# Two 2048-token attentions taken in steps of 512 queries, with four key blocks in the column tiles of the V product and the partial sums added on GpSimd

**Profile.** One profiled execution on the slowest core, in us unless ns is written; L12 is line 12 of the kernel. 1 busy time (PEld: TensorE's weight loads), 2 busy tenths in 40 slices (PEclk: granted clock), 3 DMA queues, 4 the chain that ended last, 5 costly groups with the idle time before them and its releaser, 6 DMA issues. The chain is left out here.

```text
span 2088.9 us, 42262 instructions
## 1 busy us (share of the span) xinstructions
PE 1853.9 (89%) x12264; PEld 807.0 (39%) x12264; DVE 1468.4 (70%) x2946; ACT 1224.6 (59%) x2949; POOL 316.6 (15%) x366
## 2 busy tenths in 40 slices
PE   3799999999999999689977899665799999999888
PEld 1122222222222222346654566442234444344446
DVE  5888888888888885267755677646677877777232
ACT  2067676676766768457752777422466666666440
POOL 2000000000000000155532555400000000000010
PEclk9599999999999999879998999886899999999965
DMA  3311000000000000301100001005110000000100
GB/s 112 103 79 61 0 0 0 0 0 0 0 0 0 0 0 1 135 19 24 28 20 3 22 23 28 14 13 153 76 79 8 0 0 0 0 0 1 35 0 21
DMA packets 31605, 55.56 MB, mean 27 GB/s; under 512 B 13286, under 2 KB 16856, under 8 KB 31032
## 3 DMA queue, kind: packets, MB, share of 16 engines
q1 hardware_dynamic: 26732, 47.69, 6.9%
q10 hardware_dynamic: 1740, 6.69, 1.4%
q0 software_dynamic: 3072, 0.40, 0.1%
HBM read 35.75 MB, written 9.44 MB: 22 GB/s over the span
## 5 line engine op out<-in xcount | busy, mean ns | idle before, releaser
L376 ACT ACTIVATE mix_probs<-mix_ps_exp 128x512 f32<-128x512 f32 (+3 forms) x1952 | 859.5, 516 | 471.1 <-PE mix_ps_exp L304 368.0
L389 DVE TENSOR_REDUCE mix_part_max<-mix_ps_max 128x1 f32<-128x512 f32 (+3 forms) x1664 | 989.2, 652 | 203.1 <-PE mix_ps_max L284 116.2
L284 PE MATMUL mix_ps_max<-mix_KS,mix_QS 96*128 (+2 forms) x1664 | 628.6, 386 | 74.8 <-SPq L236 31.9
L304 PE MATMUL mix_ps_exp<-mix_QS,mix_KS 99*128 (+4 forms) x1952 | 603.4, 341 | 1.2 <-ACT mix_probs L376 0.8
L322 PE MATMUL mix_ps_out<-mix_probs,mix_v_head 128*32 128x512 f32 (+3 forms) x3904 | 463.0, 521 | 0.6 <-ACT mix_probs L376 0.5
L304 PEld LDWEIGHTS mix_ps_exp<-mix_QS,mix_KS 99*128 (+1 forms) x1952 | 178.1, 98 | 458.1 <-issue 255.4
L284 PEld LDWEIGHTS mix_ps_max<-mix_KS,mix_QS 96*128 (+1 forms) x1664 | 163.2, 98 | 296.8 <-DVE mix_part_max L389 126.6
L258 POOL DMA_DIRECT2D mix_QS<-mix_m_parts x96 | 47.0, 490 | 962.8 <-DVE mix_m_parts L407 959.6
L1059 ACT ACTIVATE local_probs<-local_ps_s,local_neg_max,local_inv_norm_q 128x128 f32<-128x128 f32 x256 | 113.3, 462 | 71.3 <-DVE local_neg_max L1126 71.3
L322 PEld LDWEIGHTS mix_ps_out<-mix_probs,mix_v_head 128*32 128x32 f32 x3904 | 79.9, 108 | 157.7 <-ACT mix_probs L376 123.8
L1093 DVE TENSOR_TENSOR local_straight_k<-local_ps_k,local_cos 128x512 f32<-128x512 f32 x32 | 22.1, 691 | 94.3 <-ACT local_squares_k L1019 94.3
(11 more groups left out here) (189 smaller groups left out, 1793.5 us busy)
## 6 DMA issues: line engine op xcount, KB each, us to landing
mix_QS<-q_parts SPq DMA_DIRECT2D x96, 96.0 KB
mix_KS<-k_parts SPq DMA_DIRECT2D x96, 96.0 KB
local_v_shift<-local_v SPq DMA_DIRECT2D x62, 128.0 KB, 2.2
q_parts<-proj_parts SPq DMA_DIRECT2D x6, 512.0 KB, 2.6
k_parts<-proj_parts SPq DMA_DIRECT2D x6, 512.0 KB, 2.6
mix_QS<-in_fill ACTq DMA_DIRECT2D x2, 1440.0 KB
mix_KS<-in_fill ACTq DMA_DIRECT2D x2, 1440.0 KB
mix_QS<-mix_m_parts POOLq DMA_DIRECT2D x96, 4.0 KB, 1.6
```

Of the source, the lines that this page charges most:

```text
L284: mm = nc.tensor.matmul(out[:, a:a + m], QS[0:MROW, bass.ds(h * T + i * P, P)], KS[0:MROW, bass.ds(h * T + (key0 + a), m)], start=True, st ...
L304: mm = nc.tensor.matmul(out[:, 0:n].rearrange("k (j p) -> k j p", p=P), KS[0:KROWS, bass.ds(h * T + kb * P, P)], queries[:, c, first:TPC, ...
L376: nc.scalar.activation(probs[:, pslot_of[b], c, first * P:CH], ps_exp[slot_of[u]][:, 0:(TPC - first) * P], ACT.Exp, scale=SCALE).then_inc( ...
L389: nc.vector.tensor_reduce(part_max[:, i, half:half + 1], ps_max[mslot_of[k]][:, 0:n], AX.X, ALU.max).then_inc(max_taken, 1)
```

**Timings so far.**

- median of 3 runs: 2088.29 us (2086.39 to 2090.24)
- profiled execution, span: 2088.9 us, mean granted TensorE clock 0.926
- PE busy: 1853.9 us, 89%
- DVE busy: 1468.4 us, 70%
- ACT busy: 1224.6 us, 59%
- POOL busy: 316.6 us, 15%
- window 400 to 600 us (mix0): PE 195.74, DVE 174.24, ACT 139.22, POOL 7.30 us busy of 200
- window 1500 to 1600 us (mix1): PE 97.30, DVE 78.72, ACT 67.08, POOL 6.73 us busy of 100

**Computes.**

```python
xn = _layernorm(x, axis=-1)
s = _L0_attn_ref(xn, ...)            # 16 heads: softmax(q k^T / sqrt(8)) v, then w_proj
g = _silu(_L0_ffn_ref(xn, ...))      # two layers of local attention and feed-forward
x = x + s * g
xn = _layernorm(x, axis=-1)
s = _L1_attn_ref(xn, ...)            # 16 heads, causal: softmax(q k^T / sqrt(8) + bias) v, then w_out
g = _silu(_L1_ffn_ref(xn, ...))      # shared and routed experts
x = x + s * g
```

**Change tried.** Both attentions are unrolled, and run in 64 steps of 512 consecutive queries (16 heads of 4 steps) instead of 16 heads. Maxima are folded, split and loaded per step: GpSimd splits them into columns (128 x 4), TensorE turns the three parts with one matmul, ScalarE copies them out of PSUM, and the DMAs move to SyncE's queue. Max tiles run ahead of the units by a set share of a head (LEAD), and the turn is issued eight tiles or units after the last tile of its step (TURN_LAG). One V product takes four key blocks of the same queries in the four column tiles; at the end of a step ScalarE saves the bank, and GpSimd adds the four partial sums in four operations. In the causal attention a head has 40 units and 10 V products instead of 58 and 16. Q and K rows live in three rotating stacks instead of one for every head, without the padding rows.

```diff
+KROWS = ROWS + PARTS
...
 def attention_units(causal):
...
+    return [(h * NC + c, kb, max(0, kb - c * TPC) if causal else 0)
+            for h in range(H) for c in range(NC) for kb in range((c + 1) * TPC if causal else NT)]
+def max_tiles(causal):
+    tiles = []
+    for h in range(H):
...
+            for j in range(TPC):
+                keys = (c * TPC + j + 1) * P if causal else T
+                for part, key0 in enumerate(range(0, keys, CH)):
+                    tiles.append((h * NC + c, j, part, key0, min(CH, keys - key0)))
...
+STACKS = 3
+PV_LAG = 4
+TURN_LAG = 8
+LEAD = (0.375, 0.62)
+def max_plan(units, mtiles, causal):
+    unit_work = np.array([(TPC - first) * P + CH for _, _, first in units], float)
+    tile_work = np.array([n + 80 for _, _, _, _, n in mtiles], float)
+    unit_at = (np.cumsum(unit_work) - unit_work) / unit_work.sum() * H
+    tile_end = np.cumsum(tile_work) / tile_work.sum() * H
+    plan, k, items, turns = [], 0, 0, []
+    for u, (g, _, _) in enumerate(units):
+        now = []
+        while k < len(mtiles) and (tile_end[k] <= unit_at[u] + LEAD[causal] or mtiles[k][0] <= g):
+            now.append(k)
+            items, k = items + 1, k + 1
+            if k == len(mtiles) or mtiles[k][0] != mtiles[k - 1][0]:
+                turns.append((mtiles[k - 1][0], items + TURN_LAG))
+            if turns and items >= turns[0][1]:
+                now.append(-1 - turns.pop(0)[0])
+        while turns and (items >= turns[0][1] or turns[0][0] <= g):
+            now.append(-1 - turns.pop(0)[0])
+        items += 1
+        plan.append(now)
+    return plan
...
+    plan = max_plan(units, mtiles, causal)
+    NU, NG, STEPS = len(units), len(units) // TPC, H * NC
...
+    def groups_after(u):
+        if u == NU - 1:
+            return [NG - 2, NG - 1]
+        return [(u - 3 - PV_LAG) // TPC] if u % TPC == 3 and u >= 3 + PV_LAG else []
+    def ends_step(b):
+        return b * TPC + TPC == units_before[units[b * TPC][0] + 1]
...
+        QS, KS = sb("QS", [P, STACKS, T], BF16), sb("KS", [P, STACKS, T], BF16)
+        v_head = sb("v_head", [P, 2, NT, VW], F32)
...
+        outs = sb("outs", [P, 2, CH], F32)
...
         @block.sync
...
+            def load_max(g):
+                h, c = divmod(g, NC)
+                sp.wait_ge(exp_taken, turn_at[g] + 1)
+                for part in range(PARTS):
+                    sp.dma_start(QS[ROWS + part:ROWS + part + 1, h % STACKS, c * CH:(c + 1) * CH].rearrange(
+                        "o (j p) -> o j p", p=P), m_rows[part * TPC:(part + 1) * TPC, g % 2, :]).then_inc(m_loaded[g % 2], 16)
+            load_rows(0)
+            sp.dma_start(KS[ROWS:KROWS, :, :], mem.ones[0:PARTS, :].unsqueeze(1).broadcast_to(
+                [PARTS, STACKS, T])).then_inc(ones_set, 16)
+            load_rows(1)
+            for g in range(STEPS):
+                load_max(g)
+                h, c = divmod(g, NC)
+                if c == NC - 2 and h + 2 < H:
+                    if h >= 1:
+                        sp.wait_ge(exp_scores, unit_at[units_before[h * NC] - 1] + 1)
+                    load_rows(h + 2)
...
         @block.gpsimd
...
+            def stage_v(h):
+                if h >= 2:
+                    pool.wait_ge(out_folded, (h - 1) * NC)
+                nc.gpsimd.tensor_copy(v_head[:, h % 2, :, 0:HD],
+                                      mem.v_tok[:, :, h * HD:(h + 1) * HD]).then_inc(v_staged, 1)
+            def split_max(g, folds):
+                s = g % 2
+                if folds:
+                    pool.wait_ge(out_folded, folds)
+                pool.wait_ge(max_folded, g + 1)
+                if g >= 2:
+                    pool.wait_ge(exp_scores, turn_at[g - 2] + 1)
...
+                nc.gpsimd.tensor_copy(m_cols[:, s, 0, :], neg_max[:, s, :]).then_inc(m_split, 1)
+                pool.wait_ge(m_split, 4 * g + 1)
+                nc.gpsimd.tensor_tensor(m_rest[:, :], neg_max[:, s, :], m_cols[:, s, 0, :],
+                                        ALU.subtract).then_inc(m_split, 1)
+                pool.wait_ge(m_split, 4 * g + 2)
+                nc.gpsimd.tensor_copy(m_cols[:, s, 1, :], m_rest[:, :]).then_inc(m_split, 1)
+                pool.wait_ge(m_split, 4 * g + 3)
+                nc.gpsimd.tensor_tensor(m_cols[:, s, 2, :], m_rest[:, :], m_cols[:, s, 1, :],
+                                        ALU.subtract).then_inc(m_split, 1)
+            def fold_out(g, splits):
+                h, c = divmod(g, NC)
+                pool.wait_ge(out_taken, g + 1)
+                pool.wait_ge(m_split, 4 * splits)
+                pool.wait_ge(v_staged, min(H, g // NC + 2))
...
+                    pool.wait_ge(out_folded, g)
+                nc.gpsimd.tensor_copy(lower[0:64, :], outs[64:128, g % 2, :]).then_inc(halved, 1)
+                pool.wait_ge(halved, 3 * g + 1)
+                nc.gpsimd.tensor_tensor(halves[:, :], outs[0:64, g % 2, :], lower[:, :], ALU.add).then_inc(halved, 1)
+                pool.wait_ge(halved, 3 * g + 2)
+                nc.gpsimd.tensor_copy(lower[0:VW, :], halves[VW:2 * VW, :]).then_inc(halved, 1)
+                pool.wait_ge(halved, 3 * g + 3)
+                nc.gpsimd.tensor_tensor(mem.heads_out[VW * c:VW * (c + 1), h * CH:(h + 1) * CH],
+                                        halves[0:VW, :], lower[0:VW, :], ALU.add).then_inc(out_folded, 1)
...
+            stage_v(0)
+            stage_v(1)
+            splits = 0
+            for u in range(NU):
+                for k in plan[u]:
+                    if k >= 0 and k + 1 == tiles_before[mtiles[k][0] + 1]:
+                        split_max(splits, sum(ends_step(b) for v in range(u) for b in groups_after(v)))
+                        splits += 1
+                for b in groups_after(u):
+                    if ends_step(b):
+                        g = units[b * TPC][0]
+                        fold_out(g, splits)
+                        if g % NC == NC - 1 and g // NC + 2 < H:
+                            stage_v(g // NC + 2)
...
         @block.tensor
...
+            def max_tile(k):
+                g, j, part, key0, n = mtiles[k]
+                h, c = divmod(g, NC)
+                s, i = h % STACKS, c * TPC + j
+                if k == tiles_before[h * NC]:
+                    pe.wait_ge(loads[s], n_load * (h // STACKS + 1))
+                if k >= MAX_SLOTS:
+                    pe.wait_ge(max_taken, k - MAX_SLOTS + 1)
+                out = ps_max[k % MAX_SLOTS]
...
+                mm = nc.tensor.matmul(out[:, 0:n], QS[0:ROWS, s, i * P:(i + 1) * P], KS[0:ROWS, s, key0:key0 + n],
+                                      start=True, stop=not masked)
...
+            def exp_bank(at):
+                if at >= EXP_SLOTS:
+                    pe.wait_ge(exp_taken, at - EXP_SLOTS + 1)
+                return ps_exp[at % EXP_SLOTS]
+            def transpose_max(g):
+                out = exp_bank(turn_at[g])
+                pe.wait_ge(m_split, 4 * g + 4)
+                nc.tensor.matmul(out[0:PARTS * TPC, 0:P], m_cols[:, g % 2, :, :].rearrange("p n j -> p (n j)"),
+                                 mem.ident_bf[:, :], start=True, stop=True).then_inc(exp_scores, 1)
+            def exp_unit(u):
+                g, kb, first = units[u]
+                h, c = divmod(g, NC)
+                s = h % STACKS
+                if u == units_before[g]:
+                    pe.wait_ge(m_loaded[g % 2], n_m * (g // 2 + 1))
+                out, n = exp_bank(unit_at[u]), (TPC - first) * P
...
+                mm = nc.tensor.matmul(out[:, 0:n], KS[0:KROWS, s, kb * P:(kb + 1) * P],
+                                      QS[0:KROWS, s, c * CH + first * P:(c + 1) * CH], start=True, stop=not masked)
...
+            def pv(b):
+                four = range(b * TPC, (b + 1) * TPC)
+                g = units[b * TPC][0]
+                h = g // NC
+                opens = four[0] == units_before[g]
+                pe.wait_ge(exp_taken, unit_at[four[-1]] + 1)
+                if opens:
...
+                        pe.wait_ge(out_taken, g)
+                    if units[four[-1]][2]:
+                        for j in range(1, TPC):
+                            nc.tensor.matmul(ps_out[VW * j:VW * (j + 1), :], none[:, :],
+                                             mem.ident_bf[:, :].unsqueeze(1).broadcast_to([P, TPC, P]),
+                                             start=True, stop=False, skip_group_check=True)
+                for j, u in enumerate(four):
+                    _, kb, first = units[u]
+                    cleared = opens and units[four[-1]][2] and j > 0
+                    mm = nc.tensor.matmul(ps_out[VW * j:VW * (j + 1), first * P:CH], v_head[:, h % 2, kb, :],
+                                          probs[:, b % PROB_SLOTS, j, first * P:CH],
+                                          start=opens and not cleared, stop=ends_step(b), skip_group_check=True)
...
+            for u in range(NU):
+                for k in plan[u]:
```

(234 more changed lines are left out.)

71 lines of the change are left out of this document (20 added, 51 removed).

**Forecast.** The prediction took TensorE as the bound in both attentions (98% and 97% busy). From 2088 us it took 48 for edges and causal shapes and added 27 for turns, last folds and waits: 2067 us, range 2015 to 2140.

**Effect.** New time over old: 1.0228, so slower.

The changed kernel takes 2138.11 us (median of 4 runs, 2131.11 to 2141.21) against 2088.77 us before: 1.0228 times the time, 95% interval 1.021 to 1.0246. It is slower by 49 us. The profiled execution, the fastest of the four, spans 2129.3 us, 40 us over that of the kernel before, at a mean granted clock of 0.918 (before 0.926).

What follows compares the result with a forecast made beforehand.

Steps and rivals of the forecast that it cites:

- strongest counter-case: GpSimd's chain outlasts the slack; TensorE waits at turn or load in 128 steps, 0.7 us each: 2140 us; slower 0.33.
- the term for waits: Waits behind GpSimd's fold, split, turn, copy and load: met in mix0, now and then missed in mix1, 10 us in all.
- the slack: Lead allowed before TensorE needs the maxima: eight items for the turn, about four units for the load of 1.6 us.
- The edge of the unmasked attention: Start of mix0: 24 max tiles (15 us) before the first exponential instead of 80 (about 50 us); net 22 us gained.
- The gains besides the waits: Edges of 22 and 9 us, causal shapes 17, together 48; against them turns about 7 and last folds 10.
- the 56 tiles still to be scored: Max tiles no longer ahead of mix0's first exponential take back some 12 of the 35 us, at 0.22 each.
- The fold behind the last unit: Last fold of each attention on GpSimd: four operations near 1.2 us, 10 us added for the two.
- a net gain of some 9: Edge of mix1, the causal attention: 50 max tiles ahead become about 25, some 9 us gained.
- the steady work: TensorE sets the pace, 98% busy in mix0; the change keeps this work there, one V product every 2.84 us.
- the 17 us forecast for fewer V products: Causal shapes: a product has a fixed share near 0.18 us, so 96 fewer products save about 17 us.
- the turns: 128 turns added on TensorE, about 7 us in all.
- A fold's length: GpSimd's fold, some 4.5 us, ahead of the split in its order; four operations near 1.2 us.

**Why the prediction was wrong.**

The prediction was 2067 us, faster than before; the change measures 2138.1 us, 49 slower, within 2 us of the strongest counter-case that the prediction named (2140 us, by waits of TensorE at the turn, the matmul that transposes the split maxima, and at their load).

**The main cause** is GpSimd's order in the causal attention. Three folds (additions of a step's four partial sums, 4.0 us each) end up back to back where one head's long last step is followed by the next head's two short ones. The split of the maxima is behind the third of them, and TensorE stands 2.8 us at the turn in every head; after each wait it runs at half its clock for a stretch. With nothing changed but the order on GpSimd, so that the folds come behind the two splits near them, the kernel took 2069.2 us, 69 less, and a causal head 29.8 us instead of 34.2 (30.6 before the change). Of the 4.4 us, the half clock is 1.6 and the wait 2.8: with TensorE given products during the wait, whose results are overwritten, the clock stayed full and a head took 32.6 us.

**The step that failed** is the term for waits. The prediction saw the chain and its order (the fold ahead of the split, then turn, copy and load), set it against the slack, and put it at 10 us: met in the unmasked attention, now and then missed in the causal one. The two edits that take the waits away, the order on GpSimd and max tiles that run further ahead in the unmasked attention, together give 109 us (2138.1 to 2029.0). Three things were missed. In the causal attention one fold was set against one slack for every step; the steps there hold 1, 2, 3 and 4 V products, and it is the short ones that bring three folds together. A wait that sends TensorE to half clock costs more than its length, 4.4 us for 2.8. And in the unmasked attention, where the slack is just short, every step loses a little: with the max tiles half a head ahead instead of 0.375, a head takes 46.6 us instead of 48.5, and with this edit alone the kernel takes 29 us less.

**The counter-case** had the right mechanism, by other parts: 0.7 us at each of 128 steps. In the trace it is 2.8 us once per causal head with the clock behind it, and about 0.5 us at each unmasked step (2.0 us a head of four). That its total fits within 2 us is luck: 0.7 us at 128 steps is some 90 us, where the edits against the waits gave 109, and the gains besides them came out 28 us larger than forecast, which nearly cancels.

**The edge of the unmasked attention** had the right start: 35 us earlier was forecast for its first unit (a block of scores from which exponentials are taken), and it comes 33.6 us earlier (76.7 for 110.3 us). Yet the attention as a whole takes 7 us longer. The first 14 heads take 13.5 us more. The last two, in which the kernel before had few max tiles left, take 95.5 us instead of 73.5, where 12 us were forecast for the 56 tiles still to be scored; with max tiles half a head ahead (48 tiles more than before still to be scored) they take 86.3 us, so part of the 22 us is waits. The fold behind the last unit adds another 4 us (5 forecast).

**The gains besides the waits** were too small in the forecast: its other terms give 2057 us, and the kernel with both edits measures 2029. Two things in the kernel before were left out. These are TensorE's wait behind the first head's max tiles of the causal attention, then its wait for VectorE's reductions from 300 to 700 us of the unmasked one and the busy time there:
```profile
PE mix_ps_max L284 <- DMA mix_KS<-in_fill: 17.3, 1, 17.3
```
```profile
PE mix_ps_max L284 <- DVE mix_part_max L389: 7.5, 24, 0.4
```
```profile
300.00:700.00 400.00, 391.48 (x2156) 115.38 (x2155) 347.96 (x587) 279.05 (x539) 14.32 (x33) 1.00 0.00 0
```
The first is a wait for the load of K's padding rows for the later heads, which the change no longer has. From its first max tile to its first exponential the causal attention now takes 13.2 us instead of 45.0; 6 to 8 of these 32 us come back in its last two heads with both edits, where a net gain of some 9 was forecast. The second is idle time of TensorE in the steady work, which the forecast took as unchanged: 8.5 us of 400, 1.0 us a head. With both edits a head falls from 47.8 to 46.6 us, and a causal one from 30.6 to 29.8, turns included; the 17 us forecast for fewer V products, less the turns, had made 0.8 us a causal head as well. What each of the two is worth by itself was not tried.

A fold's length was about right (4.5 us forecast, 4.0 measured), though its copies, priced like its additions at near 1.2 us, took 0.60. The Trainium skill, "GPSIMD Engine Reference", section "Engine selection", puts GpSimd at about twice VectorE's time in two-input elementwise work and at roughly the same rate in one-input work. The traces agree: 1.27 us for an addition of 512 elements against VectorE's 0.69 us for a two-input operation of 128x512, and 0.60 us for a copy against VectorE's 0.69 for one of 128x512 out of PSUM.

**What to carry to other kernels.**

On an engine that works in order, put the short link of a chain that another engine waits for (here the split of the maxima, 1 us) ahead of long work that nothing needs soon (here sums that are read after the attention), and check this where steps of unequal length follow one another, not for the average step. Count a wait of TensorE together with the time at half clock after it (here 4.4 us for 2.8). When a change is slower than it should be, look for one wait that returns once per period. Moving the long work back by one position may only pass the wait on to the next turn, as it did here (2144.2 us); moving it behind all the short links near it took the wait away (2069.2 us).

**What the runs showed of the hardware.**

- A GpSimd addition of 512 f32 elements took 1.26 to 1.27 us at 32, 64 and 128 partitions: halving the partitions, as the fold does, saves no time in an operation.
- Waits of 2.8 us every 34 us, in a stretch where TensorE is otherwise busy, brought the granted clock to a mean of 0.92; with idle products in place of the wait it was 1.00.
